# Dividing the softmax probabilities on GpSimd in nearly every superstep, with chunks and norms spread over supersteps and more filler transposes on TensorE

## What was changed

`divider` gives DVE only steps 32 and 33 of the first three images' supersteps (six divisions in all); GpSimd has the others, 142 instead of 85. The chunks and norms of images 1 to 3, which GpSimd had all in one row at step 11, are each bound to a superstep, behind its division. TensorE gets more filler transposes in the first image, and six new groups of six (`hold`): ahead of `sums` in images 1 to 3 and ahead of one turn in images 0 to 2. They write into the bank that the following job overwrites. The last values of the last image are computed in step 22 instead of 24.

```diff
--- before.py
+++ after.py
@@ -138,7 +138,7 @@
 
     for b, (values, *queries) in BANDS.items():
         for t in range(2):
-            put(values, "v", b, t)
+            put(22 if (img, b) == (B - 1, NBAND - 1) else values, "v", b, t)
         order = (1, 0, 2) if b in (0, NBAND - 1) else (1, 2, 0)
         for step, k in zip(queries, order):
             put(step, "qk", b, k)
@@ -201,7 +201,7 @@
 
 
 
-WARM = {-SS + MEAN0 - 2: 12, -SS + SUMS: 4, -SS + OUT - 1: 9, -SS + MEAN1: 24}
+WARM = {-SS + MEAN0 - 2: 48, -SS + SUMS: 4, -SS + OUT - 1: 9, -SS + MEAN1: 24}
 
 
 def duos(step):
@@ -234,21 +234,13 @@
 
 def divider(g):
 
-
-
-
-
-    k = g % SS
-    if g >= SS * (B - 1):
-        return "pool"
-    return "dve" if MEAN0 <= k <= CENTRE + 1 or CHUNKS <= k < MINIMA[1] or k >= MEAN1 else "pool"
-
+    return "dve" if MEAN1 <= g % SS <= HEAD and g < SS * (B - 1) else "pool"
 
 
 PARTS0 = ((0, 2), (2, 4), (4, 6), (6, TT))
 STAGES0 = {"log": (14, 17, 20, 22), "cosines": (15, 18, 21, 22), "exp": (16, 19, 22, 23), "minima": (16, 19, 22, 23),
            "firsts": (16, 19, 22, 23), "masks": (17, 20, 22, 23)}
-LAST_WARM = 2
+LAST_WARM = 3
 STAGES = {"cosines": COSINES, "exp": (COSINES[0] + 1, COSINES[1] + 1), "minima": MINIMA, "firsts": FIRSTS_OF, "masks": MASKS}
 EXP_AND_LN = 6
 
@@ -707,11 +699,14 @@
                     for c in range(2, TT):
                         chunk(img, c)
                     return
-                for c in range(2, TT):
-                    chunk(img, c)
-                    inverse_norms(img, c - 2)
-                inverse_norms(img, TT - 2)
-                inverse_norms(img, TT - 1)
+
+            def chunk_step(c):
+
+                return CHUNKS + (6 * c - 1) * FEATS // (6 * TT)
+
+            def norms_step(c):
+
+                return min(CHUNKS + (6 * c + 3) * FEATS // (6 * TT) + 2, COSINES[0 if c < PARTS[0][1] else 1])
 
             def normal_band(img, b):
                 pool.wait_ge(s_nmr.sem, s_nmr.at(img, 3))
@@ -737,8 +732,14 @@
                     pool.wait_ge(s_vbias.sem, 16)
                     nc.gpsimd.tensor_scalar(edge[0:WP, 0:EDGE, :], edge[0:WP, EDGE:EDGE + 1, :].broadcast_to([WP, EDGE, C]),
                                             -1.0, None, ALU.mult).then_inc(s_edge.sem, 1)
-                if lay and lay[1] == CHUNKS:
-                    rest_of_chunks(lay[0])
+                if g == -SS + CHUNKS:
+                    rest_of_chunks(0)
+                if lay and lay[0]:
+                    for c in range(TT):
+                        if c >= 2 and lay[1] == chunk_step(c) - 1:
+                            chunk(lay[0], c)
+                        if lay[1] == norms_step(c):
+                            inverse_norms(lay[0], c)
                 for b in range(2):
                     if lay and lay[1] == MEAN1 + b:
                         normal_band(lay[0], b)
@@ -1276,6 +1277,11 @@
                 for _ in range(n):
                     mm_t(psS[0][:, 0:128], id_s[:, :], id_s[:, :])
 
+            def hold(ps, n):
+
+                for _ in range(n):
+                    mm_t(ps[:, 0:128], id_s[:, :], id_s[:, :])
+
             def copied(img, d):
                 pe.wait_ge(s_trs[d % 2].sem, s_trs[d % 2].at(img, d // 2 + 1))
 
@@ -1334,6 +1340,8 @@
                 bank_free(job)
                 ps = side(job)
                 if kind == "turn":
+                    if job[2] == 2 * (HEAD - TURN) and img < B - 1:
+                        hold(ps, 6)
                     turn(ps, img, job[2])
                     return
                 if kind == "attend":
@@ -1381,8 +1389,8 @@
                         warm(8)
                     pe.wait_ge(s_sum.sem, s_sum.at(img, job[2] + 1))
                     mm(ps[0:HC, 0:2], g_s[:, :], ssum[:, :], start=True, stop=True)
-                    if img == 0 and job[2] == 1:
-                        warm(5)
+                    if img == 0:
+                        warm(5 + 3 * (1 - job[2]))
                     pe.wait_ge(s_sq.sem, s_sq.at(img, 2 * PIECES * (job[2] + 1)))
                     last = mm(ps[0:HC, 2:2 + 2 * PIECES], g_s[:, :], ssq[:, :, :].rearrange("p t k -> p (t k)"), start=True, stop=True)
                 elif kind == "shift":
@@ -1396,6 +1404,8 @@
                 elif kind == "centres":
                     if img == 0:
                         pe.wait_ge(s_w1.sem, 16 * len(TOKENS))
+                    if img == 0:
+                        warm(14)
                     pe.wait_ge(s_pooled.sem, s_pooled.at(img, 1))
                     for t in range(2):
                         mm(ps[0:16, 0:D0], pooled[0:KP[t], t, :], wq[0:KP[t], t, 0, HM:HM + D0], start=(t == 0), stop=(t == 1))
@@ -1403,10 +1413,11 @@
                     last = mm_t(ps[0:16, D0 + HC + 1:D0 + C + 1], pooled[0:HC, 1, :], id_s[0:HC, 0:HC])
                 elif kind == "spread":
                     if img == 0:
+                        warm(8)
                         pe.wait_ge(s_csq.sem, 1)
                         warm(4)
                         pe.wait_ge(s_cn2.sem, 1)
-                        warm(6)
+                        warm(9)
                     pe.wait_ge(s_cunit.sem, s_cunit.at(img, 1))
                     for m in range(2):
                         last = mm_t(ps[:, 16 * m:16 * m + 16], cent[:, 128 * m:128 * m + 128], id_s[0:16, 0:16])
@@ -1437,17 +1448,19 @@
                 elif kind == "sums":
                     if img == 0:
                         last_part = len(PARTS0) - 1
-                        warm(6)
+                        warm(8)
                         pe.wait_ge(s_nd.sem, 2 * TT)
-                        warm(5)
+                        warm(9)
                         pe.wait_ge(s_exponents.sem, last_part + 1)
-                        warm(LAST_WARM)
+                        warm(32)
                         pe.wait_ge(s_e.sem, nth(0, last_part))
                         for step in range(1, 8):
                             warm(LAST_WARM)
                             pe.wait_ge(s_chain.sem, 7 * last_part + step)
                         warm(2)
                         pe.wait_ge(s_rest.sem, 16 * len(RESTS))
+                    if img:
+                        hold(ps, 6)
                     pe.wait_ge(s_won.sem, nth(img, len(parts(img)) - 1))
                     emptied(("tok", img, TT - 1, 1))
                     emptied(("centres", img))
```

## The program it belongs to

```python
# layer 0, on gn(x)
cn = centers / clip(norm(centers)); xn = xf / clip(norm(xf))
sim = sigmoid(beta + alpha * einsum('bmc,bnc->bmn', cn, xn))
sim = sim * one_hot(argmax(sim, axis=1))
agg = (einsum('bmn,bnc->bmc', sim, vf) + center_values) / (mask.sum(-1) + 1.0)
out = conv1x1(unfold(einsum('bmn,bmc->bnc', sim, agg)), W2, b2)
x = x + out
# layer 1, on gn(x)
q, k, v = split(conv1x1(gn(x), qkv_w, qkv_b))
attn = softmax(stack([sum_d(q * shifted(k, i)) for i in range(49)]) + bias_table)
out = sum_i(attn[i] * shifted(v, i))
x = x + conv1x1(out, proj_w, proj_b)
```

## Baseline

| | us |
|---|---|
| time, median of 3 runs | 892.42 |
| time of the profiled execution | 891.95 |
| its span on the slowest core | 890.2 (all cores 885.9 to 890.2) |
| TensorE busy | 831.2 (93%) |
| DVE busy | 650.0 (73%) |
| ScalarE busy | 602.6 (68%) |
| GpSimd busy | 366.8 (41%) |
| TensorE's share of the chain that ended last | 77% |
| TensorE's granted clock, cores' means | 0.983 to 0.996 |
| granted clock from 60 to 70 us, 70 to 80 us | 0.93, 0.56 |
| GpSimd, norms of the second image, first start to last start | 179.5 to 246.5 |

### Its profile

How to read it: one execution, slowest core, us unless ns; L and a number is a source line. 1 busy time by engine, 2 the same in 40 slices (tenths; PEclk the granted TensorE clock), 3 DMA queues, 4 the chain that set the end, 5 groups by cost and what they waited for, 6 DMA issues and landing times.

```text
span 890.2 us, 29103 instructions; the slowest of 8 cores (885.9 to 890.2 us)
## 1 busy us (share of the span) xinstructions
PE 831.2 (93%) x10929; PEld 570.8 (64%) x10929; DVE 650.0 (73%) x2244; ACT 602.6 (68%) x2089; POOL 366.8 (41%) x302
## 2 busy tenths in 40 slices
PE   1897989999999999999998999999999999999997
PEld 1675646676666666676766666567767666666665
DVE  5464588865976788857796779876696777777774
ACT  4360478657677769676676768766767866776685
POOL 5330133377632223455852313447752223443353
PEclk9997999999999999999999999999999999999999
DMA  8015132210423152202305042212024032233241
GB/s 195 18 31 137 27 61 54 51 52 9 92 53 75 34 110 76 60 18 45 83 12 117 17 104 68 64 36 60 19 43 86 11 68 52 54 74 65 48 99 33
DMA packets 59617, 53.65 MB, mean 60 GB/s; under 512 B 10533, under 2 KB 56678, under 8 KB 59478
## 3 DMA queue, kind: packets, MB, share of 16 engines
q1 hardware_dynamic: 59222, 51.69, 26.8%
q10 hardware_dynamic: 256, 0.10, 0.1%
HBM read 31.56 MB, written 20.28 MB: 58 GB/s over the span
## 4 chain that ended last, share of the span: by engine, by line
PE 77%; DVE 13%; issue 4%; ACT 3%; DMA 2%; POOL 1%; SPq 0%; ACTq 0%; DVEq 0%
PE bank L1541 14%; PE bank L1429 10%; PE bank L1509 8%; PE bank L1532 7%; PE bank L1346 6%; PE bank L1348 6%; PE bank L1489 5%; PE bank L1377 4%; PE bank L1317 4%; PE bank L1369 4%; PE bank L1323 2%; DVE msc L966 2%; DVE prob L1239 2%; ACT sq L814 2%; PE bank L1458 1%
## 5 line engine op out<-in xcount | busy, mean ns | idle before, releaser
L774 ACT ACTIVATE prob<-msc,nmx 128x196 f32<-128x196 f32 x588 | 264.1, 454 | 25.9 <-DVE nmx L966 24.7
L730 POOL TENSOR_TENSOR prob<-prob,rden 128x784 f32<-128x784 f32 x85 | 127.0, 1494 | 280.3 <-DVE rden L1227 280.3
L966 DVE CUSTOM_DVE_ANT_0 msc<-bank,bmask 128x196 f32<-128x196 f32 x588 | 177.3, 357 | 52.2 <-PE bank L1532 50.7
L1541 PE MATMUL bank<-id_s,prob 128*112 128x128 f32 x1176 | 160.1, 279 | 7.9 <-DVE prob L1239 2.8
L783 ACT ACTIVATE probT<-bank 112x512 f32<-112x512 f32 x211 | 124.7, 591 | 25.3 <-PE bank L1541 25.0
L1541 PEld LDWEIGHTS bank<-id_s,prob 128*112 128x112 f32 x1176 | 123.6, 133 | 22.9 <-issue 7.1
L691 POOL TENSOR_TENSOR nrm<-nrm,nhalf 112x16 f32<-112x16 f32 x42 | 123.1, 2946 | 28.2 <-DVE nrm L1167 28.2
L1429 PE MATMUL bank<-wq,xtok 97*112 97x288 f32 x448 | 118.5, 406 | 0.3 <-DVE wq L1097 0.3
L774 ACT ACTIVATION_READ_ACCUMULATOR prob<-msc,nmx 128x1 f32 x588 | 114.6, 195 | 0.0
L1509 PEld LDWEIGHTS bank<-probT,vring 112*32 112x32 f32 (+1 forms) x4704 | 74.3, 109 | 48.5 <-issue 45.3
L1509 PE MATMUL bank<-probT,vring 112*32 112x64 f32 (+1 forms) x4704 | 98.8, 222 | 3.6 <-ACT probT L783 1.9
(11 more groups left out here) (163 smaller groups left out, 1265.0 us busy)
## 6 DMA issues: line engine op xcount, KB each, us to landing
vring<-value_map SPq DMA_DIRECT2D x256, 73.5 KB
value_map<-vst SPq DMA_DIRECT2D x56, 168.0 KB
out<-xbuf SPq DMA_DIRECT2D x56, 168.0 KB, 3.1
xbuf<-in_x SPq DMA_DIRECT2D x12, 672.0 KB, 7.4
xbuf<-in_x SPq DMA_DIRECT2D x4, 336.0 KB, 7.9
mask_scratch<-in_table SPq DMA_DIRECT2D x48, 1.5 KB
wq<-in_w1t SPq DMA_DIRECT2D x2, 192.0 KB
mask_scratch<-bmask SPq DMA_DIRECT2D x1, 294.0 KB
```

Source lines behind the costliest of these rows:

```text
L730: nc.gpsimd.tensor_tensor(four, four, rden[:, k % 2, :, None].broadcast_to([128, 4, NK]), ALU.mult)\
L774: last = nc.scalar.activation(prob[:, n % PROBS, j, 0:NK], msc[:, n % SCORED, j, :], ACT.Exp, bias=nmx[:, n % SCORED, j:j + 1], scale=-1.0 ...
L966: last = nc.vector.tensor_tensor_reduce(out=msc[:, n % SCORED, j, :], in0=psS[2 * (n % 2) + j][:, 0:NK], in1=bmask[:, n % 2, pair, :], sca ...
L1541: last = mm_t(ps[0:KA, 256 * j + 128 * k:256 * j + 128 * k + 128], prob[:, (STEPS * img + d) % PROBS, j, KA * k:KA * k + KA], id_s[:, :])
```

## Forecast, written ahead of the run

TensorE was taken to set the pace, busy for 831.2 of 890.2 us. From 892.4 us, the terms -4 + 1.5 + 2.5 - 1.5 - 4 + 1.5 = -4 us gave 888.4 us, range 881 to 896; faster 0.63.

## On the chip

The kernel now needs 1.7% more time.

The changed kernel took 907.25 us (median of 4 runs, 906.88 to 908.23) against 893.16 us for the kernel before in the same measurement: ratio 1.0169, 95% interval 1.0152 to 1.0187. It is slower by 14 us. The profiled span is 905.1 us, 14.9 more than before.

A forecast was written before the change was run, and what follows sets the result against it.

The forecast's parts named there:

- the average load: GpSimd in twelve supersteps with chunks and norms: 70 us of work in about 76, late by up to 4 us.
- the slack: Between division and turn lies nearly a superstep, so only 1.5 us of GpSimd's lateness come through.
- strongest other side: Full GpSimd queue delays chunks, cosines and maxima by 3 us in three images; freed DVE time gives nothing: 898 us; slower 0.22.
- The clock: TensorE after the holds: a clock that dips less later may give 1.5 us back.
- DVE's freed time: 57 of 63 divisions leave DVE, 55.6 us off it; late DVE work stands behind TensorE's short waits: 4 us gained.
- The price of a division: Each moved division leaves DVE at 0.975 us and costs GpSimd 1.494; 85.2 us are added to GpSimd.
- The first image: Fillers at the start: 4 us back from TensorE's clock, less 1 and 0.5 us for fillers running over their waits.
- The holds: Six groups of six transposes, 5.0 us of new TensorE work; three stand in waits of about 0.9, so 2.5 stay.

## Looking back

### Why the prediction was wrong

The prediction was 888.4 us with a range of 881 to 896; the kernel took 907.25. It expected faster and the kernel is slower.

**The main cause.** The moved divisions cost 22 us and outweigh everything else in the change: with only the old division of labour put back, the kernel took 885.2 us instead of 907.3. The larger part of it is GpSimd's queue in the supersteps where it also makes the next image's chunks and norms. With the 39 divisions of steps 11 to 23 (the steps with chunks and norms, in three images) back on DVE the kernel took 892.9 us, and DVE's waiting for norms fell from 23.4 to 3.8 us. That it is the fullness of the queue and not the slower division is shown from the other side: with all divisions left on GpSimd, but the power operations cut from 16 columns to 2 (2.90 to 0.69 us each, which leaves most norms as plain squares), the kernel took 889.1 us.

**The failed step: the average load.** The prediction set 70 us of GpSimd work against "about 76" us of time in twelve supersteps, found it late by up to 4 us at worst, and let 1.5 us come through. The sum of work was right (divisions of 1.49, norm pairs of 5.75 and chunks of 2.05 to 2.6 us were measured after too), the comparison was not. The supersteps are of unequal length: in the trace before, three in a row near the end of the stretch last 5.7, 2.9 and 4.7 us (from 238.86 to 252.22 us), and GpSimd was given 7.25, 1.5 and 7.25 us in them. It ran without a gap from 232.77 to 255.77 us. What came through, by the start of DVE's reciprocal in each superstep, was 14.25 us in three images, 13.0 of it without a fall of TensorE's clock.

**The failed step: the slack.** The prediction measured lateness against the path from division to turn, where nearly a superstep lies between. The nearer deadline was another: the cosines on DVE (similarities times norms), which wait for all norms of a part in the same superstep in which the last of them are made. DVE works in order, so the maxima of the next attention superstep stood behind the cosines. With the cosines made independent of the norms, the kernel took 899.2 us, so this way carries 8 us. The rest of the stretch is read from TensorE's waits in that kernel and not separated by a run: the late chunk (1.5 us an image) and late probabilities (6.4 us in nine).

**What was named and undersized.** The prediction's strongest other side was this very mechanism: chunks, cosines and maxima late by 3 us in each of three images, 898 us. It was 14.25 / 3 = 4.8 us an image, and a further loss that the prediction did not have stood beside it. The sum written for it (892.4 + 4.5 + 4 - 4 + 1) also has no term of 9 us; the forecast's own terms with 9 for the queue and nothing for DVE's time give 892.4 - 2.5 + 2.5 - 1.5 + 9 = 899.9 us. (In the forecast's work for GpSimd, five chunks of 2.3 are 11.5 us and not 11.6, which changes nothing.)

**The missing term.** Steps 8 to 10, where the centres are formed: three of the moved divisions an image stand there. They cost 6.4 us by the same measure. It is no full queue. With the division gone from DVE, the DVE operation that writes the centres starts together with a GpSimd chunk and takes 2.28 us instead of 0.41, so that TensorE waits 2.0 us for the centres instead of 1.0, in each of three images. On cores whose clock did not fall this cost 1.09 us an image, 3.3 in all; on the slowest core the granted clock stood at 0.50 for 3.4 us behind two of the three waits, 1.5 and 1.6 us. With only these nine divisions back on DVE the operation took 0.41 us again, the whole 6.4 us were gone and the kernel took 904.9 us. That is only 2.3 less, because the clock of its slowest core fell longer later on (twice for 6.8 us, 2.8 and 2.9 us lost); its median core gained 4.6.

**The clock.** The prediction hoped for 1.5 us from a clock that dips less behind the holds. At the place of one of them the granted clock was 0.50 for 3.4 us on the slowest core before, behind waits of TensorE of 0.9 and 0.7 us, and it did not fall there on any core of a kernel with holds. But the new waits brought falls of their own, which cost 4.3 us on the slowest core of the changed kernel (1.5 + 1.6 + 1.2).

**The gain that was not there.** 4 us were booked for DVE's freed time. DVE's busy time fell by 41 us (650.0 to 609.0); where nothing hid it, in the kernel whose powers were cut to 2 columns, it brought 0.6 us an image, 1.9 us in all. DVE was at 73% and waited mostly for TensorE, so its division was seldom what TensorE waited for: 2.8 us in three waits, as the trace before showed. GpSimd at 41% looked the freer engine, but the average hid that its work is bunched: in the 83 us of the second image's feature steps it was busy for 53.4 before, for 69.8 of 88 after. The Trainium skill (Perfetto Trace Analysis, Optimization Strategy) says that a kernel can have several regimes with a different most-contended engine in each. This trace shows such regimes in GpSimd's load, 41% over the span and 64% in that stretch, but the busiest engine stayed TensorE, 82.2 of the 83 us before and 83.6 of the 88 after.

**The price of a division.** It was taken from rows, 1.494 us on GpSimd and 0.975 on DVE, a ratio of 1.53, and stayed so (1.496). The Trainium skill (GPSIMD Engine Reference, Elementwise — side-by-side cycle accounting) has a measured ratio of 1.96 for a two-input addition of 2048 float32 a partition; for this multiplication of 784 the measured 1.53 decides. Neither figure was the trouble.

**What held.** The first image: 2.5 us of gain were expected (4 from the clock, 1.5 given back by fillers that run over), and the first attention superstep came 3.7 us earlier on the slowest core and 4.6 by the median of eight; 72 transposes fill the wait of 3.39 us, the granted clock there rose from 0.56 to 1.00, and the 56 aggregation matmuls fell from 4.58 to 2.49 us. The holds were booked at 2.5 us of cost, as three of the six were thought to stand in no wait; all six stand in waits of 0.9 us. Without them the kernel with the old division of labour took 886.5 us, and with them 885.2 on another chip, ratios 0.9914 and 0.9920 to their own kernels before, which is no difference.

**Open.** Not separated by a run: how the -8 us of the change without its divisions are shared between the first image's fillers, the spreading of chunks and norms and the moved values. By the traces about 5 us of it stand ahead of the first attention superstep (median of eight cores), up to 1.0 in steps 11 to 26, and 2.3 in steps 27 to 36 of the second image. The last is no gain of the typical core: six of the eight cores before took 51.95 us there, as the slowest core of every changed kernel does, and the slowest core before took 54.25, some 1.6 of it for the clock that fell; the other 0.7 is not explained. That the long DVE operation is what makes the centres late is read from traces, of eight cores each of the kernels with and without these nine divisions on GpSimd. Why it stands beside the chunk and not when it starts 0.9 us into one, as before, they do not show.

### What to carry to other kernels

Before work is moved to an engine that looks idle, add up its list superstep by superstep against each superstep's own length, from the trace, and carry the backlog forward; an average over the stretch hides three short supersteps with long work. Look for the first consumer in time, not for the consumer of what was moved: the division had a superstep of slack, but the norms behind it in the same queue had none, and an engine that waits in order for them delays all that stands behind. A time of the slowest core mixes the loss with falls of the clock that come and go from core to core: judge a single repair also by the same steps on all cores, and on those whose clock did not fall. Here that turned a loss that seemed to have moved elsewhere into one that was gone.

### What the runs showed of the hardware

A GpSimd power of two operands costs by the column: 0.69 us for 112 x 2, 2.90 us for 112 x 16, while a multiplication of 128 x 784 takes 1.49. So 16 columns of powers cost as much as two multiplications of 784 columns, and the norms, 16 columns wide, took 120.9 us of GpSimd's 444.9.

A DVE operation can take as long as the GpSimd work beside it. Three small ones did in images 1 to 3 after the change (slowest core): the centres took 2.28 us instead of 0.41 (to 157.30 us, beside a chunk that ended at 157.03), a 96 x 2 product 1.09 instead of 0.15 (148.65 to 149.74, beside a division from 148.24 to 149.73), and another 0.82 instead of 0.16 (145.78 to 146.60, beside a division from 145.09 to 146.58). Moving work from DVE to GpSimd can so make DVE slower.

After waits of TensorE of 1.5 to 2.0 us in all the granted clock fell to 0.50 for 3.4 us (or 6.8) on some cores and on others not, in the same execution and at the same place. One such fall of 3.4 us cost 1.2 to 1.6 us in steps 8 to 26, about as much as the wait itself.

The sign of the overfull queue was the idle time ahead of the divisions on GpSimd: 17.8 us from 170 to 257 us in the kernel after, and 43.5 us from 170 to 253 with the short powers. The idle time ahead of the norms was 0.0 in both.
